# Ridge attention with rank-8 projection: thin bases as rows, the residual norm on VectorE, and the same streams in a new order

## The chip, the core and the metric

One core of one Trainium2 chip runs the whole program. The core has TensorE (PE), which multiplies matrices into the eight PSUM banks; VectorE (DVE), ScalarE (ACT) and GpSimd (POOL), which work on SBUF, the first two also on PSUM; SyncE (SP), which only issues DMAs here; and 16 DMA engines. The metric is the device time of one execution in microseconds, lower is better.

## The reference, cut to what matters

Shapes: x is 4 x 1024 x 256, there are 16 heads of 64, chunks of 128 rows (32 chunks), rank 8, a hidden layer of 1024. `step` runs over the chunks of one head, with `U0` the first 8 columns of the identity and two rounds of the loop. x is normalized, attended (with a residual of its own), added, and then passed through a feed-forward part with binarized weights.

```python
def step(S, qkv):
    Qc, Kc, Vc = qkv
    G = Kc.T @ Kc + RIDGE_EPS * I
    W = jnp.linalg.solve(G, Kc.T @ Vc)
    U = U0
    for _ in range(POWER_K):
        U, _ = jnp.linalg.qr(W @ U)
    Wr = U @ (U.T @ W)
    S_new = DECAY_ALPHA * S + Wr
    out = SCALE * (Qc @ S_new)
    return (S_new, out)
...
x = x + _L0_attn_ref(_layernorm(x, axis=-1), L0_attn_ln_g, L0_attn_ln_b, L0_attn_Wq, L0_attn_Wk, L0_attn_Wv, L0_attn_Wo)
x = x + _L0_ffn_ref(_layernorm(x, axis=-1), L0_ffn_w1, L0_ffn_b1, L0_ffn_w2, L0_ffn_b2)
```

## The kernel before, in words

The kernel is one program without run-time loops. Each engine has its own instruction list, worked in order, and the engines meet in semaphores. `plan()` makes the list `ORDER` of steps once, as Python, from tables of costs in microseconds (`PE_WEIGHT`, `ACT_WEIGHT`, `DVE_WEIGHT`, `LOAD`); every engine walks through `ORDER` and issues its part of each step. `plan()` also gives every step its PSUM bank (one or two, `BANKS`), and a step waits until the bank's former step is drained. `follows` and `frees` say which steps must have ended or have been placed before a step. The steps come in streams: loads for the solves, two Schur streams, the main stream, the tail, the lead (solves) and the turns. At each point the first stream in this list whose head can start within 0.25 us is taken.

The work is in 32 chunks c (eight to a batch), 16 pairs of chunks e, and 32 turns r, one for each chunk.

- Prologue: x comes in nine groups (1, 3, then 4 chunks). DVE makes the statistics and `xhat` (the product of both norms); POOL makes `rstd`, and also the residual: a second rstd in `first`, four subtract-multiplies into `lng` (L629), an add (L632), a store to `res_d`. Between groups POOL clears `rr` (group 3) and `lt` (group 4). ACT's `place_eyes`, right after step FB, waits for these two memsets.
- Main stream per chunk: T (transpose of xhat, L1137), KA, KB, VA, VB (projections of keys and values, L1146), G (Gram matrices, L1168; ACT copies them and SP stores them to `gc_d`). Weights of the feed-forward part (FA, FT, FB) and QT go between them.
- DVE sweeps: the leading 32x32 half of all 128 Gram matrices of a batch is inverted in 32 pivots (L1013, L1018, L1024), loaded and stored by POOL (SLOAD, SSTORE). There are eight sweeps, two per batch: sweep (0, b) of the leading halves, then sweep (1, b) of the Schur complements.
- Schur streams per pair: LC (loads by SP, after sweep (0, b) is stored), SP (L1198), SX (L1211), SV (L1224).
- Lead per pair: LS and LU (loads after sweep (1, b) is stored), S (L1236), U (L1246; ACT copies it to `cu` in two halves, L846), W for each chunk (L1259; ACT copies it to `ww`, L853).
- Tail per pair: Y (basis, L1272: W's transpose times its first 8 columns), Z (L1284: W times the basis, L1290: the basis' own Gram matrix), BQ and BO (factors for queries and output, L1299). Y and Z come out as 8 columns per head; ACT copies them into the block layouts `y2` and `zt`, two instructions each. A small 8x8 inverse per batch (MLOAD, SML on DVE, MSTORE, MI, MB) follows.
- Turns: LF, LR (loads), NB (L1323), AU (L1330; DVE decays the state, L1073), AT (L1337; DVE adds the residual and makes statistics, POOL `rs3`), X3 (DVE: x3, its fp16 high part and the low part, L1092 to L1097), Y3 (PE transposes both parts, L1349; ACT casts to `y3t`), HID (L1361), GE0, GE1 (ACT: gelu), LO0, LO1 (POOL), OUT (L1371; DVE finishes, SP stores).

## Time and profile before

| | |
|---|---|
| median of 2 runs | 1015.29 us (1013.66 to 1016.93) |
| the profiled execution | 1011.54 us, its span 1009.7 us |
| PE busy | 845.0 us (84%), mean granted clock 0.882 of full |
| DVE / ACT / POOL busy | 618.3 (61%) / 478.7 (47%) / 270.1 us (27%) |
| instructions | 35682, of them 15626 PE matmul records |
| DMA | 116.60 MB; 149184 of 214297 packets under 512 B |

In the page's 40 slices of 25 us the clock stands at 9 tenths or full in most of the first 400 us and in the last 100, and at 5 to 8 tenths in most slices between. "Idle before, releaser" is the time that an engine stood before a group of instructions and what ended it; "issue" means that the profile shows nothing that it waited for.

### The profile page before, as it was taken

How to read it: one execution, taken by the hardware profiler on the slowest of the kernel's cores; microseconds unless marked ns; L12 is line 12 of the kernel's file. 1: busy time of each engine (PE TensorE's matmuls, PEld its weight loads, DVE VectorE, ACT ScalarE, POOL GpSimd, SP SyncE). 2: the span in 40 equal slices, each digit the busy share in tenths (PEclk: the TensorE clock that was granted, in tenths of full speed). 3: DMA queues.
4: the chain of work that ended last, by engine and by line, in shares of the span. 5: the costliest groups of instructions: out<-in, count | busy, mean ns of one | idle time of the engine just before them, and what ended most of it. 6: DMA issues, size and time to landing. Idle time of an engine off the chain costs nothing.

```text
span 1009.7 us, 35682 instructions
## 1 busy us (share of the span) xinstructions
PE 845.0 (84%) x15626; PEld 589.5 (58%) x15626; DVE 618.3 (61%) x1294; ACT 478.7 (47%) x940; POOL 270.1 (27%) x314
## 2 busy tenths in 40 slices
PE   5969999579988999777878957788698688968996
PEld 2535555345555555665657755566576576756765
DVE  2222298299990799997072873989977411076664
ACT  2844444245444454333333354556454344547675
POOL 7999300101000200001010122545211201234544
PEclk9989999689989999856787987989687878889999
DMA  8533312663464726685334664312543544122210
GB/s 303 166 117 128 105 53 72 158 158 104 128 164 118 182 85 159 165 206 116 80 84 102 164 155 107 101 54 74 136 100 80 149 92 110 49 66 74 74 54 27
DMA packets 214297, 116.60 MB, mean 115 GB/s; under 512 B 149184, under 2 KB 200768, under 8 KB 213120
## 3 DMA queue, kind: packets, MB, share of 16 engines
q1 hardware_dynamic: 208672, 93.10, 36.1%
q0 software_dynamic: 5472, 21.24, 6.5%
q8 instruction: 124, 2.03, 0.8%
q14 instruction: 29, 0.24, 0.1%
HBM read 61.22 MB, written 53.08 MB: 113 GB/s over the span
## 4 chain that ended last, share of the span: by engine, by line
PE 52%; issue 14%; DVE 7%; DMA 6%; ACT 4%; POOL 3%; SPq 3%; POOLq 0%; DVEq 0%; ACTq 0%
PE psum L1146 12%; PE psum L1299 7%; PE psum L1259 4%; PE psum L1272 4%; PE psum L1371 3%; PE psum L1168 3%; DMA schur_mem<-lead_d 3%; PE psum L1224 2%; PE psum L1284 2%; PE psum L1361 2%; PE psum L1337 2%; PE psum L1246 2%; PE psum L1198 2%; PE psum L1211 2%; POOL hsplit L718 2%
## 5 line engine op out<-in xcount | busy, mean ns | idle before, releaser
L1146 PE MATMUL psum<-wkv,xhat 128*128 128x512 f32 x512 | 245.9, 632 | 10.5 <-ACT xhat L788 10.5
L1018 DVE SCALAR_TENSOR_TENSOR outer<-sweep_mem,rd 128x992 f32<-128x992 f32 (+30 forms) x248 | 192.3, 775 | 8.7
L1024 DVE TENSOR_TENSOR sweep_mem<-sweep_mem,outer 128x992 f32<-128x992 f32 (+30 forms) x248 | 180.9, 729 | 8.5
L1146 PEld LDWEIGHTS psum<-wkv,xhat 128*128 128x128 f32 x512 | 99.0, 201 | 126.0 <-issue 116.0
L796 ACT COPY kv<-psum 128x512 f32<-128x512 f32 x128 | 75.0, 586 | 133.9 <-PE psum L1146 133.8
L718 POOL TENSOR_TENSOR hsplit<-ht,hsplit 128x512 f16<-128x512 f32 x64 | 77.0, 1205 | 194.1 <-ACT hsplit L908 194.0
L903 ACT ACTIVATE ht<-psum,b1c,alpha 128x128 f32<-128x128 f32 x256 | 96.7, 461 | 43.9 <-PE psum L1361 43.9
L1371 PE MATMUL psum<-s2t,hsplit 128*128 128x256 f16 x512 | 66.7, 287 | 2.9 <-POOL hsplit L718 2.9
L1361 PEld LDWEIGHTS psum<-y3t,s1t 128*128 128x128 f16 x1024 | 58.8, 99 | 13.2 <-issue 11.7
L1361 PE MATMUL psum<-y3t,s1t 128*128 128x128 f16 x1024 | 64.2, 222 | 1.4 <-issue 1.4
L1168 PE MATMUL psum<-kv 128*64 128x128 f32 x1024 | 64.2, 279 | 0.0
L1371 PEld LDWEIGHTS psum<-s2t,hsplit 128*128 128x128 f16 x512 | 52.1, 103 | 16.0 <-issue 4.1
L1168 PEld LDWEIGHTS psum<-kv 128*64 128x64 f32 x1024 | 56.3, 138 | 4.6 <-issue 4.2
L1259 PE MATMUL psum<-cu,rr 64*64 64x64 f32 x1024 | 40.0, 251 | 17.5 <-ACT cu L846 14.0
L1073 DVE SCALAR_TENSOR_TENSOR state<-state,psum 128x512 f32<-128x512 f32 x28 | 19.1, 682 | 51.5 <-PE psum L1330 51.5
L1272 PE MATMUL psum<-ww 64*64 64x8 f32 x1024 | 39.7, 212 | 12.7 <-ACT ww L853 7.4
L1259 PEld LDWEIGHTS psum<-cu,rr 64*64 64x64 f32 x1024 | 34.8, 161 | 23.6 <-issue 23.4
L1337 PE MATMUL psum<-state,xhat 128*128 128x256 f32 x128 | 39.2, 433 | 11.0 <-DVE state L1073 10.5
L1299 PE MATMUL psum<-wqt,y 128*32 128x256 f32 x512 | 47.8, 530 | 0.2 <-issue 0.2
L1272 PEld LDWEIGHTS psum<-ww 64*64 64x64 f32 x1024 | 38.1, 156 | 16.2 <-issue 15.6
L1198 PE MATMUL psum<-schur_mem 32*32 32x32 f32 x1024 | 22.8, 203 | 29.0 <-DMA schur_mem<-lead_d 27.7
L1013 DVE RECIPROCAL rd<-sweep_mem 128x1 f32<-128x1 f32 x256 | 41.6, 163 | 7.5
(126 smaller groups left out, 1339.2 us busy)
## 6 DMA issues: line engine op xcount, KB each, us to landing
gc_d<-gc SPq DMA_DIRECT2D x32, 512.0 KB, 3.3
schur_mem<-gc_d SPq DMA_DIRECT2D x32, 384.0 KB, 5.3
f_d<-fac SPq DMA_DIRECT2D x16, 512.0 KB, 3.7
fl<-f_d SPq DMA_DIRECT2D x32, 256.0 KB, 2.6
sv_d<-sv SPq DMA_DIRECT2D x16, 384.0 KB, 3.1
lead_d<-sweep_mem POOLq DMA_DIRECT2D x4, 1024.0 KB, 5.7
schur_mem<-lead_d SPq DMA_DIRECT2D x32, 128.0 KB, 5.1
r_d<-pt SPq DMA_DIRECT2D x16, 256.0 KB, 2.1
```

The lines of the kernel that those rows point to most:

```text
L718: nc.gpsimd.tensor_tensor(hsplit[:, r % 2, 1, t].rearrange("p t r -> p (t r)"), ht[:, BANK * n:BANK * (n + 1)], hsplit[:, r % 2, 0, t].rea ...
L796: nc.scalar.copy(kv[:, n, BANK * half:BANK * (half + 1)], place(step, c)).then_inc(drain(step, c), 1)
L903: nc.scalar.activation(ht[:, P * t:P * (t + 1)], place("HID", r)[:, P * t:P * (t + 1)], ACT.Gelu, scale=alpha1[:, t:t + 1], bias=b1c[:, t: ...
L1018: V.scalar_tensor_tensor(out=tile, in0=a[:, t, t + 1:HALF].unsqueeze(2).broadcast_to([P, m, HALF]), scalar=rd[:, t:t + 1], in1=a[:, t, t + ...
L1024: V.tensor_tensor(rest, rest, tile, ALU.subtract).then_inc(swept, 1)
L1146: ins = mm(dst[:], xnt[:, c, t], wkv[:, n, t, BANK * half:BANK * (half + 1)], start=t == 0, stop=t == KT - 1)
L1168: ins = mm(dst[side(a), P * h:P * (h + 1)], kv[:, 0, cols], kv[:, :, cols], start=True, stop=True)
L1259: ins = mm(dst[side(a ^ n), at:at + HD], u if turned else r, r if turned else u, start=True, stop=True)
L1272: ins = mm(dst[side(a), at:at + RANK], ww[side(a), c, 8 * n + 4 + q], ww[side(a), c, 8 * n + q, 0:RANK], start=True, stop=True)
L1299: ins = mm(dst[rows(q), DM * c:DM * (c + 1)], columns(thin, c, q, n), weights[:, 2 * q + n], start=n == 0, stop=n == 1)
L1361: ins = mm(dst[:, P * t:P * (t + 1)], s1t[:, k, P * t:P * (t + 1)], y3t[:, part, k], start=k + part == 0, stop=k + part == KT)
L1371: ins = mm(dst[:, 0:DM], hsplit[:, r % 2, part, t], s2t[:, t], start=t + part == 0, stop=t + part == FT)
```

## The change

1. Y gives rows: the 8 columns of W are now the stationary operand and W's transpose moves (64 columns), so a head's basis comes out as 8 rows of 64. ACT copies the rows into a new tile `thin`; the new step YT transposes `thin` with four 128x128 transposes; ACT copies the result into `y2` in four pieces. Z's products turn likewise, with the new step ZT. `wo` is loaded in four DMAs, in the layout that ZT leaves.
2. The residual norm of the prologue goes from POOL to DVE; POOL keeps two pows, the loads and the stores. The memsets stay between groups.
3. Y3 transposes the 32-bit x3 (two transposes); ACT casts the high part from PSUM, DVE subtracts it from PSUM for the low part. `x3split` goes.
4. Costs and due times in the planner change; the loop that takes the next step is rewritten. `mprod` shares memory with `outer`, with two waits on DVE for it.

```diff
-BANKS = dict(T=1, KA=1, KB=1, VA=1, VB=1, G=2, FT=2, FB=1, QT=1, SP=1, SX=1, SV=2, S=1, U=2, W=2, Y=1, Z=2, BQ=1, BO=1,
+BANKS = dict(T=1, KA=1, KB=1, VA=1, VB=1, G=2, FT=2, FB=1, QT=1, SP=1, SX=1, SV=2, S=1, U=2, W=2, Y=2, YT=1, Z=2, ZT=1, BQ=1, BO=1,
...
-                 W=1.05, Y=1.0, Z=.95, BQ=1.8, BO=1.8, NB=.5, AU=.9, AT=.95, Y3=.4, HID=1.9, OUT=1.8)
+                 W=1.1, Y=.8, YT=.45, Z=1.2, ZT=.45, BQ=1.87, BO=1.87, NB=.57, AU=.95, AT=.95, Y3=.35, HID=1.87, OUT=1.85)
...
-LOAD = dict(LC=6.0, LS=6.0, LU=5.0, LF=4.0)
+LOAD = dict(LC=7.5, LS=7.5, LU=6.0, LF=5.0)
...
-                staged.append((j, now["pe"] + 6.0))
+                staged.append((j, now["pe"] + 10.5))
...
-    tail = every("Y", "Z", "BQ", "BO")
+    tail = every("Y", "YT", "Z", "BQ", "ZT", "BO")
...
-        heads = [stream for stream in streams if stream and stream[0][0] in BANKS]
...
-        k = next(i for i, t in enumerate(starts) if t <= now["pe"] + .25)
-        put(*heads[k].pop(0))
+        able = [stream for stream in streams if stream and stream[0][0] in BANKS
+                and can_start(*stream[0]) <= now["pe"] + .25]
...
+        stream = able[0]
+        put(*stream.pop(0))
...
             for g, size in enumerate(GROUPS):
                 n = g % 2
-                pool.wait_ge(spread_ready, g + 1)
+                pool.wait_ge(spread_ready, 2 * g + 2)
...
+                for m in range(2):
+                    nc.gpsimd.tensor_tensor(rstd[:, m, 0:size], spread[:, m, 0:size], half_neg[:, 0:size], ALU.pow
+                                            ).then_inc(rstd_ready, 1)
...
-                for k in range(size):
-                    nc.gpsimd.tensor_scalar(lng[:, n, k], xg[:, n, k], mv[:, n, k, 0:1], first[:, 1, k:k + 1],
-                                            ALU.subtract, ALU.mult).then_inc(hat1_done, 1)
-                pool.wait_ge(hat1_done, FIRST[g] + size)
-                nc.gpsimd.tensor_tensor(lng[:, n, 0:size], lng[:, n, 0:size], xg[:, n, 0:size], ALU.add).then_inc(res_ready, 1)
...
+                dve.wait_ge(rstd_ready, 2 * g + 2)
                 for k in range(size):
+                    link(V.tensor_scalar(lng[:, n, k], xg[:, n, k], mv[:, k, 0:1], rstd[:, 1, k:k + 1], ALU.subtract, ALU.mult))
                 settle()
+                V.tensor_tensor(lng[:, n, 0:size], lng[:, n, 0:size], xg[:, n, 0:size], ALU.add).then_inc(res_ready, 1)
...
+            def thin_rows(step, e):
+                src = pieces(place(step, e), BANK)[:, :, 0:4 * HD].rearrange("p b (c n e) -> p c b n e", c=2, n=2)
+                for c in range(2):
+                    dst = thin[:, c].rearrange("p (n b e) -> p b n e", n=2, b=2)
+                    ins = nc.scalar.copy(dst, src[:, c])
+                ins.then_inc(drain(step, e), 1)
...
+            def turned_rows(step, e, thin_columns):
...
                 for a in range(2):
+                    for n in range(2):
+                        ins = nc.scalar.copy(dst[side(a), :, n, :, 2 * n + a], src[side(a), :, n])
...
-            def basis(e):
+            def basis_rows(e):
...
-                                ins = mm(dst[side(a), at:at + RANK], ww[side(a), c, 8 * n + 4 + q],
-                                         ww[side(a), c, 8 * n + q, 0:RANK], start=True, stop=True)
+                                ins = mm(dst[o:o + RANK, at:at + HD], ww[side(b), c, 8 * n + q, 0:RANK],
+                                         ww[side(b), c, 8 * n + 4 + q], start=True, stop=True)
...
+            def turn_rows(step, e, rows_step):
+                dst = begin(step, e)
+                pe.wait_ge(*is_drained(rows_step, e))
+                for c in range(2):
+                    for n in range(2):
+                        at = P * (2 * c + n)
+                        ins = nc.tensor.transpose(dst[:, at:at + P], thin[:, c, P * n:P * (n + 1)], ident[:])
...
-                nc.scalar.copy(y3t[:].rearrange("p a t r -> p (a t r)"), place("Y3", r)).then_inc(drain("Y3", r), 1)
+                nc.scalar.copy(y3t[:, 0].rearrange("p t r -> p (t r)"), place("Y3", r)[:, 0:DM]).then_inc(y3_high, 1)
...
-                V.tensor_scalar(x3split[:, 0], x2, mv3[:, 0:1], rs3[:], ALU.subtract, ALU.mult).then_inc(ln3_step, 1)
-                dve.wait_ge(ln3_step, 4 * r + 4)
-                V.tensor_tensor(x3split[:, 1], x3, x3split[:, 0], ALU.subtract).then_inc(x3_ready, 1)
+                V.tensor_scalar(x3, x2, mv3[:, 0:1], rs3[:], ALU.subtract, ALU.mult).then_inc(x3_ready, 1)
+
+            def turned(r):
...
+                V.tensor_tensor(y3t[:, 1].rearrange("p t r -> p (t r)"), place("Y3", r)[:, 0:DM],
+                                y3t[:, 0].rearrange("p t r -> p (t r)"), ALU.subtract).then_inc(drain("Y3", r), 1)
```

**Three places in the order.** The rows show an engine's instructions as the program issues them; line numbers are those of each version.

PE from chunk 15's last transpose to the first crosses, before (L1137 is T, L1168 G, L1198 SP, L1146 projections of two matmuls each, L1211 SX):

```order
L1137 MATMUL psum<-ident,xhat 128x128 x2
L1168 MATMUL psum<-kv 64x128 x16
L1146 MATMUL psum<-wkv,xhat 128x512 x8
L1137 MATMUL psum<-ident,xhat 128x128 x2
L1168 MATMUL psum<-kv 64x128 x16
L1198 MATMUL psum<-schur_mem 32x32 x32
L1146 MATMUL psum<-wkv,xhat 128x512 x2
L1211 MATMUL psum<-schur_mem,pt 32x32 x2
```

The same place now (L1171 is T, L1202 G, L1180 projections, L1232 SP, L1188 and L1191 QT, L1245 SX):

```order
L1171 MATMUL psum<-ident,xhat 128x128 x2
L1202 MATMUL psum<-kv 64x128 x16
L1180 MATMUL psum<-wkv,xhat 128x512 x6
L1232 MATMUL psum<-schur_mem 32x32 x32
L1188 MATMUL psum<-ident,ww 128x128
L1191 MATMUL psum<-ident,ww 64x128 x2
```

Before, SP of pair 0 stands right behind G of chunk 15; now three projections of chunk 16 stand between them, and QT comes before the crosses.

PE in pair 4, before, from Y to the first W of the next pair (L1272 is Y, L1236 S of the next pair, L1284 and L1290 Z, L1299 BQ and BO, L1246 U, L1259 W):

```order
L1272 MATMUL psum<-ww 64x8 x32
L1236 MATMUL psum<-lps 32x32 x32
L1284 MATMUL psum<-y,ww 64x8 x32
L1290 MATMUL psum<-y 32x32 x16
L1299 MATMUL psum<-wqt,y 32x256 x16
L1299 MATMUL psum<-wo,zt 32x256 x16
L1246 MATMUL psum<-vv,st 32x64 x32
L1259 MATMUL psum<-cu,rr 64x64 x4
L1259 MATMUL psum<-rr,cu 64x64 x4
```

The same pair now, up to BO (L1306 is Y, L1270 S, L1316 YT and ZT, L1280 U, L1326 and L1332 Z, L1342 BQ and BO, L1293 W, of which each chunk has 8 such rows):

```order
L1306 MATMUL psum<-ww 8x64 x32
L1270 MATMUL psum<-lps 32x32 x32
L1316 MATMUL psum<-ident,thin 128x128 x4
L1280 MATMUL psum<-vv,st 32x64 x32
L1326 MATMUL psum<-y 32x32 x16
L1332 MATMUL psum<-ww,y 8x64 x32
L1342 MATMUL psum<-wqt,y 32x256 x16
L1293 MATMUL psum<-cu,rr 64x64 x4
...
L1316 MATMUL psum<-ident,thin 128x128 x4
...
L1342 MATMUL psum<-wo,zt 32x256 x16
```

U moved from the end of the pair to a place ahead of Z, the next pair's W lie on both sides of ZT, and BO, which stood before U, now stands between W and the next Y.

POOL in group 4 of the prologue, before (L615 and L622 are the two pows, L629 and L632 the residual, L596 and L637 load and store):

```order
L615 TENSOR_TENSOR rstd<-spread,half_neg 128x4
L619 TENSOR_SCALAR first<-mv 128x4
L622 TENSOR_TENSOR first<-first,half_neg 128x4
L629 TENSOR_SCALAR sweep_mem<-sweep_mem,mv,first 128x256 x4
L632 TENSOR_TENSOR sweep_mem<-sweep_mem 128x1024
L596 DMA sweep_mem<-in_L_attn_x_dram 128x4x256
L637 DMA res_d<-sweep_mem 128x4x256
L644 MEMSET lt 128x512
```

The same group now (L618 are both pows, L600 and L623 load and store):

```order
L618 TENSOR_TENSOR rstd<-spread,half_neg 128x4 x2
L600 DMA sweep_mem<-in_L_attn_x_dram 128x4x256
L623 DMA res_d<-sweep_mem 128x4x256
L630 MEMSET lt 128x512
L618 TENSOR_TENSOR rstd<-spread,half_neg 128x4 x2
```

The residual's arithmetic left POOL; the memset still follows group 4's store.

## Rows read from the trace of the kernel before

**Rows 1.** Timeline, 50 to 64 us: start, duration, engine, line, operation [idle <-releaser].
```profile
50.85 4.85 POOL L629 TENSOR_SCALAR sweep_mem<-sweep_mem,mv,first 128x256 f32<-128x256 f32 x4 [0.17 <-issue]
53.74 0.38 PE L1137 MATMUL psum<-ident,xhat 128*128 128x128 f32 x2
55.78 2.34 POOL L632 TENSOR_TENSOR sweep_mem<-sweep_mem 128x1024 f32<-128x1024 f32 x1
60.03 0.54 POOL L644 MEMSET lt<- 128x512 f32 x1
60.66 0.62 ACT L755 COPY rr<-ident 32x512 f32<-32x512 f32 x1 [6.29 <-POOL lt L644]
63.93 1.19 PE L1146 MATMUL psum<-wkv,xhat 128*128 128x512 f32 x1 [7.91 <-ACT xhat L788]
```

**Rows 2.** Timeline, 176 to 200 us.
```profile
182.81 0.63 SPq L553 DMA_DIRECT2D gc_d<-gc  x1
186.87 1.92 PE L1198 MATMUL psum<-schur_mem 32*32 32x32 f32 x64 [10.82 <-DMA schur_mem<-lead_d]
188.71 3.78 PE L1146 MATMUL psum<-wkv,xhat 128*128 128x512 f32 x4
```

**Rows 3.** Stages: length, busy PE, PEld, DVE, ACT, POOL; clock; DMA share, GB/s.
```profile
187.00:198.00 11.00, 11.00 (x201) 6.32 (x200) 2.97 (x5) 3.64 (x7) 2.83 (x3) 0.52 0.71 160
401.00:467.00 66.00, 49.31 (x1737) 40.02 (x1738) 62.21 (x111) 24.71 (x43) 3.39 (x4) 0.69 0.66 158
467.00:551.00 84.00, 64.59 (x2069) 51.20 (x2060) 31.08 (x77) 29.87 (x53) 8.01 (x15) 0.72 0.47 101
578.00:718.00 140.00, 103.19 (x1816) 80.68 (x1807) 108.68 (x226) 76.34 (x170) 54.67 (x61) 0.88 0.38 104
718.00:882.00 164.00, 140.85 (x4122) 111.50 (x4123) 72.41 (x159) 73.53 (x145) 24.02 (x35) 0.80 0.40 97
```

**Rows 4.** Timeline of PE, 509 to 536 us, one pair.
```profile
515.83 2.04 PE L1272 MATMUL psum<-ww 64*64 64x8 f32 x64 [1.21 <-ACT ww L853]
...
527.39 1.10 PE L1246 MATMUL psum<-vv,st 32*32 32x64 f32 x64
...
534.79 1.45 PE L1272 MATMUL psum<-ww 64*64 64x8 f32 x24 [1.20 <-ACT ww L853]
```

**Rows 5.** Waits over the run: us in total, times, longest us.
```profile
PE psum L1349 <- DVE x3split L1097: 25.0, 21, 7.2
PE psum L1259 <- ACT cu L846: 14.0, 6, 2.3
PE psum L1211 <- issue: 13.7, 9, 4.0
PE psum L1272 <- ACT ww L853: 7.4, 7, 1.2
...
DVE sweep_mem L1010 <- DMA sweep_mem<-gc_d: 71.4, 3, 30.1
```

**Rows 6.** Groups by line: busy us, mean ns | idle before, releasers.
```profile
L1097 DVE TENSOR_TENSOR x3split<-x,x3split 128x256 f16<-128x256 f32 x32 | 13.6, 425 | 1.1
L888 ACT COPY nb<-psum 128x256 f32<-128x256 f32 x32 | 11.9, 373 | 25.6 <-PE psum L1323 25.3
L998 DVE TENSOR_SCALAR xhat<-sweep_mem,mv,rstd 128x256 f32<-128x256 f32 x32 | 11.1, 409 | 52.4 <-POOL rstd L615 52.4
L870 ACT COPY ms<-psum 128x64 f32<-128x64 f32 x16 | 3.4, 212 | 23.9 <-PE psum L1290 23.9
```

**Rows 7.** Timeline of PE, 567 to 579 us, at a clock near full.
```profile
570.51 2.04 PE L1272 MATMUL psum<-ww 64*64 64x8 f32 x64
572.48 1.13 PE L1337 MATMUL psum<-state,xhat 128*128 128x256 f32 x4
573.54 1.11 PE L1284 MATMUL psum<-y,ww 64*64 64x8 f32 x64
...
574.86 1.95 PE L1299 MATMUL psum<-wqt,y 128*32 128x256 f32 x32
576.59 1.95 PE L1299 MATMUL psum<-wo,zt 128*32 128x256 f32 x32
```

More of the change, by code:

```diff
@@ L120, in advance_dve @@
                 which, b = sweep_order[j]
-                at["swept", which, b] = now["dve"] + 5.0
+                at["swept", which, b] = now["dve"] + 6.0
                 if which == 0:
@@ L167, in put @@
                 end = now["act"] + .15
+                if step in DVE_WEIGHT:
+                    now["dve"] = max(now["dve"], end) + DVE_WEIGHT[step]
+                    end = now["dve"] + .15
             elif step == "HID":
@@ L243, in plan, with pause @@
     streams = loads + schur + [main, tail, lead, turn]
+    def pause():
+        now["pe"] += .25
+        advance_dve()
+        for b in small_done:
+            at["small", b] = small_done[b]
     while any(streams):
@@ L246, in plan @@
             settle(stream)
-        heads = [stream for stream in streams if stream and stream[0][0] in BANKS]
-        if not heads:
-            now["pe"] += .25
-            advance_dve()
-            for b in small_done:
-                at["small", b] = small_done[b]
-            continue
-        starts = [can_start(*stream[0]) for stream in heads]
-        first = min(starts)
-        if first > now["pe"] + .25:
-            now["pe"] += .25
-            advance_dve()
-            for b in small_done:
-                at["small", b] = small_done[b]
-            continue
-        k = next(i for i, t in enumerate(starts) if t <= now["pe"] + .25)
-        put(*heads[k].pop(0))
+        able = [stream for stream in streams if stream and stream[0][0] in BANKS
+                and can_start(*stream[0]) <= now["pe"] + .25]
+        if not able:
+            pause()
+            continue
+        stream = able[0]
+        put(*stream.pop(0))
     return order, sweep_order, where, before
@@ L356, in build @@
         ms = sb("ms", [P, 2, HALF])
+        thin = sb("thin", [P, 2, 4 * HD])
         fac = sb("fac", [P, 2, 2 * DM])
@@ L647, in _ @@
                     nc.gpsimd.memset(zt[:], 0.0).then_inc(cleared, 1)
+                    nc.gpsimd.memset(thin[:], 0.0).then_inc(cleared, 1)
             def load_sweep(j):
@@ L946, in _ @@
                 elif step == "Y":
+                    basis_rows(c)
+                elif step == "YT":
                     basis(c)
@@ L949, in _ @@
                     products(c)
+                elif step == "ZT":
+                    product_columns(c)
                 elif step == "BQ":
@@ L1117, in _ @@
                     third_norm(c)
+                elif step == "Y3":
+                    turned(c)
                 elif step == "OUT":
@@ L1290, in products @@
                             ins = mm(dst[rows(q), at:at + HALF], y, y, start=n == 0, stop=n == 1)
+                for c in range(2):
+                    for n in range(2):
+                        for q in range(QUADS):
+                            for b in range(2):
+                                o, at, u = HALF * q, BANK * b + HD * (2 * c + n), RANK * (2 * n + b)
+                                ins = mm(dst[o:o + RANK, at:at + HD], columns(y2, c, q, n)[side(b), u:u + RANK],
+                                         ww[side(b), c, 8 * n + q], start=True, stop=True)
                 ins.then_inc(fill("Z", e), 1)
@@ L1341, in turn @@
             def turn(r):
-                if r == 0:
-                    pe.wait_ge(eye16_done, 1)
                 dst = begin("Y3", r)
                 pe.wait_ge(x3_ready, r + 1)
-                for part in range(2):
-                    for t in range(KT):
-                        at = P * (2 * part + t)
-                        ins = mm(dst[:, at:at + P], x3split[:, part, P * t:P * (t + 1)], ident16[:], start=True, stop=True)
+                for t in range(KT):
+                    ins = nc.tensor.transpose(dst[:, P * t:P * (t + 1)], x3[:, P * t:P * (t + 1)], ident[:])
                 ins.then_inc(fill("Y3", r), 1)
@@ L1406, in _ @@
                 elif step == "Y":
-                    basis(c)
+                    basis_rows(c)
+                elif step == "YT":
+                    turn_rows("YT", c, "Y")
                 elif step == "Z":
                     products(c)
+                elif step == "ZT":
+                    turn_rows("ZT", c, "Z")
                 elif step == "BQ":
```

140 lines of the change are left out of this document (70 added, 70 removed).

## Prediction

> **What bounds the kernel now.** I read the busy time by stage first, then the waits by engine, then the timeline at the places that they name. In every long stage TensorE (PE) holds the end, but with three different losses. *First*, PE starts chunk 4's projections at 63.93 after idling for 7.91 us [rows 1]. ScalarE (ACT) stood 6.29 us before a copy into `rr`, for a memset of `lt` that GpSimd (POOL) issued only at 60.03, behind group 4's residual norm: four instructions of 4.85 us together and an add of 2.34 [rows 1]. *Second*, PE stands from 176.05 to 186.87, 10.82 us, for the first swept blocks; the projection behind that takes 3.78 us for four matmul records [rows 2], and in the 11 us from 187 the mean granted clock is 0.52, near 1.2 GHz, with PE busy all of them [rows 3]. *Third*, in the stages where chunk pairs are solved PE is neither full nor fast: 49.31 of 66 us busy at clock 0.69, 64.59 of 84 at 0.72, 140.85 of 164 at 0.80 [rows 3]. Busy time times clock tells what that work would take at 2.4 GHz: 34.0, 46.5 and 112.7 us. So 32.0, 37.5 and 51.3 us of these stages are lost to waits and to the lower clock. One pair, from one Y to the next, takes 18.96 us [rows 4]. In it PE stops twice with a releaser: up to 2.3 us before W, for ACT's copies into `cu`, and 1.2 us before Y, for ACT's copies into `ww`; over the run 14.0 and 7.4 us, and 13.7 more at the Schur crosses with no visible cause ("issue") [rows 5]. VectorE (DVE) runs close beside PE. Before three sweeps it idles 71.4 us for Gram blocks that PE makes late, 30.1 at one of them [rows 5]; in 578 to 718 it is busy 108.68 of 140 us [rows 3], and there both engines count.
>
> **What each part costs or gives.** The loop that picks the next step is written shorter but picks as before: the first stream in the list whose head can start within 0.25 us. The order moves because steps, weights and due times change.
>
> *The residual norm goes from POOL to DVE.* For a group of four, POOL loses 4.85 and 2.34 us [rows 1]. DVE gains four subtract-multiplies at 0.41 and one add of 1024 columns, at most four times the 0.425 of a 256-column tensor-tensor [rows 6]: 3.3 us, at a time when no sweep runs. The two were side by side before and now stand in a row, so a group gets some 3 to 4 us shorter rather than 7, and in five groups the memset of `lt` moves from 60.03 to about 45. PE comes there at about 54, when T of chunk 4 ends (53.74 and 0.38) [rows 1]: **-7.9 us**. If DVE took 2 us more a group, this cover would be gone; the bounds are 0 and -7.9.
>
> *The first Schur step.* Sweep 0 was held by the last residual store and by Gram 7; both come earlier, the Gram by 7.9, and I put the sweep 11 us earlier. In the new order three more projections stand between G15 and SP0; one took 3.78 us at half clock [rows 2], so 1.9 at full. G15 ends at 168, PE is at SP0 at 173.8, and the blocks land 11 earlier than 186.87, at about 175.8: a gap of 2 instead of 10.82, **-9 us**, and of the 11 us at 0.52 about **-5**. In the SP queue the store of G15's Gram stood behind the load for SP0 and went out at 182.81 [rows 2]; it moves up alike, and so does sweep 1, which reads it. Batch 2's Gram comes some 20 us earlier, and so sweep 3, which waited 30.1. DVE thus moves up with PE and is not the bound ahead of 500 us.
>
> *Y and Z with rows out instead of columns.* Y was 32 matmuls with 64 stationary columns and 8 moving ones, 1.97 us from its start to the next step's [rows 7]. Now 8 are stationary and 64 move, and the four column groups alternate. No row shows that shape. Nearest is U (32 stationary, 64 moving, as many matmuls) at 1.10 us [rows 4]; the bounds are half of that and the old 1.97; I take 1.1. Z was 1.32 in all [rows 7] and keeps its count: unchanged, by the same bounds ±0.9. New are YT and ZT, four 128x128 transposes each, where two take 0.38 [rows 1]: 0.5 to 0.76, I take 0.55. The work is then +0.2 us a pair.
>
> *Changes of tile shape.* Between steps of one shape the next starts 0.22 us ahead of the previous end (574.86 and 1.95 against 576.59), between different shapes 0.07 (570.51 and 2.04 against 572.48) [rows 7]. The new order has about 6 more changes a pair, 0.1 to 0.15 us each: +0.6, some 10 us over 16 pairs. The Trainium skill, page "TensorEngine Tiling (Array Packing)", section Key Properties, says that changing the tiling mode, not just the tile, drains the TensorE; this speaks against weaving more shapes into each other, and the trace agrees that a change costs something. Priced by that rule, as an estimate with the whole 0.22 us of overlap lost each time, it would be 21 us, and the sum below 11 us worse.
>
> *ACT.* Per pair the rows of Y and of Z now take two copies of 128x256 each (0.373, as `nb`) and their columns four copies of 64 elements each (0.212, as `ms`) [rows 6], 3.2 us; what goes are four copies of 128 elements, between the same two rows, about 0.26 each. So +2.2 us. ACT is busy 29.87 of 84 us in 467 to 551 [rows 3], 7.3 a pair, and comes to 9.5, below PE's 12, so it stays hidden while other matmuls lie beside the copies. There the new order matters: U now stands ahead of Z and BQ, which cover `cu`'s copies (1.3 and 1.7 us against the wait of 2.3); BO stands between the last W and the next Y; S, U and W stand between Y, YT, Z and ZT. Walking through a pair with these durations I find PE idle for about 0.3 of 12.2 us. I allow 2 more for what such a walk leaves out, so a pair takes near 14 instead of 19 to 20.
>
> *Sum for the pairs.* 467 to 551 (four pairs and a little): of 37.5 lost, 10 stay, work +3: **-24**. 718 to 882 (eight pairs, four to five turns): of 51.3 lost, 24 stay, since sweep 7 and the small inverses still hold something, work +6: **-21**. 401 to 467, held by loads and "issue": **-4**.
>
> *The turns.* DVE drops x3's two split operations (the second 0.425 [rows 6], the first alike) for one subtraction of that size; PE does two transposes for four matmuls, 0.38 [rows 1] either way. x3 comes 0.85 earlier, which removes part of the 25.0 us that Y3 waited for it [rows 5], but AT behind it still waits for the state. I take **-9** of these 25, most of it in 578 to 718, where DVE is near full; the bounds are 0 and -25. The low part of HID's input now comes from DVE behind ACT's cast; AT, OUT and NB lie between Y3 and its HID and cover it, and without them it would cost 0.8 us a turn.
>
> Sum: 7.9 + 9 + 5 + 24 + 21 + 4 + 9 = 80 us off the profiled execution's 1011.5 (span 1009.7 and 1.8 around it; the two runs' median is 1015.3): **931 us**.
>
> **Rivals.**
> *The clock stays low.* The stops at W and Y go, but the "issue" stops may come more densely, as the same instructions fall in less time. A pair of 11.9 us of work at a clock of 0.72 takes 16.5, and at 0.69, as in 401 to 467, 17.2: 2 to 3 us less than now, so -30 over 12 pairs where I have -49; with half of the turns' gain lost too, about 960. For it: the 11 us right after a stop ran at 0.52 [rows 3]. Against: most stops with a releaser go.
> *Only the prologue's gain.* If the sweeps set the pace from 500 us on (DVE 108.68 of 140 us), PE arrives earlier at the same waits: -22 and little more, about 988.
> *Slower: the chain Y, YT, Z, ZT lies bare.* ACT works strictly in order. If its `cu` copies get ahead of the columns of YT or the rows of Z, PE stands at ZT and BO as it now does at W. Bare, the chain adds 0.75 + 0.55 + 0.85 twice to a pair, 4.3 us, and 69 over 16 pairs; with the waits at W and Y left as well, 69 - 22 = +47: about 1058. It turns the sign from 1.4 us bare a pair on, where it has eaten the 22.
> *Better.* The clock near 1 in all pairs and no stops: another 34 us (the 10 and 24 that I left), about 897.
>
> **How the numbers follow.** Forecast (905 to 950) 0.42; clock stays low (950 to 980) 0.24; prologue only (980 to 1000) 0.12; in between (1000 to 1036) 0.07; slower, 0.06; better (below 905) 0.09. The likeliest is 931. Leaving out 1 in 10 at either end gives 895 to 990, which takes in the bounds of the memset's cover and of the shape changes. A measurement of this kernel can tell about 2% from no change, that is under 995 or over 1036: three quarters of "prologue only" are under 995, so faster 0.84, same 0.10, slower 0.06.
>
> **What would show it.** Right: the 7.91 us at chunk 4 gone and the 10.82 at SP0 near 2; sweep 1 at about 184 and sweep 3 at about 313; pairs at 13 to 14 us; waits of W for `cu` and of Y for `ww` near zero; clock above 0.85 in the pair stages; Y at 1.1 us. Wrong: ACT over 85% busy in a pair with BO or ZT waiting for it; YT or ZT at over 0.8; pair stages under 0.75 of clock; a sweep that waits for nothing but the previous one while PE stands.

## The result, and the profile after

The changed kernel takes 949.89 us in the median of 11 runs (940.73 to 955.08), against 1013.59 us of the kernel before beside it (10 runs): a ratio of 0.936, 95% interval 0.932 to 0.941. The ratio is that of the means and leaves out one run (955.08 us) that fell in a slower state. The median is 19 us above the forecast of 931 and inside the range of 895 to 990. The profiled execution has a span of 949.8 us for 1009.7.

Where the 60 us of the span come from, by the start of one step in both timelines, beside what I had put down for that stretch:

| stretch | before | after | forecast | measured |
|---|---|---|---|---|
| start to the last projection (VB31) | 399.5 | 369.5 | -22 | -30.0 |
| VB31 to Y2 | 76.8 | 74.0 | -4 | -2.8 |
| Y2 to BO7 (pairs 2 to 7) | 100.3 | 93.5 | -24 | -6.8 |
| BO7 to S8 (turns) | 141.5 | 131.4 | -9 (turns) | -10.1 |
| S8 to BO15 (pairs 8 to 15) | 161.4 | 148.9 | -21 | -12.5 |
| BO15 to the last OUT | 124.3 | 125.8 | (in the 9) | +1.6 |

The prologue gave 8 us more than I said and the pairs 26 us less. First the prologue, in the timeline of the changed kernel, answering [rows 1] and [rows 2] (start, duration, engine, line, operation):

```profile
41.75 0.55 POOL L630 MEMSET lt<- 128x512 f32 x1
...
54.84 0.62 ACT L742 COPY rr<-ident 32x512 f32<-32x512 f32 x1
...
58.11 1.96 PE L1180 MATMUL psum<-wkv,xhat 128*128 128x512 f32 x4 [1.64 <-ACT xhat L775]
...
173.59 1.20 PE L1232 MATMUL psum<-schur_mem 32*32 32x32 f32 x64
```

The memset of `lt` is issued at 41.75 instead of 60.03, the copy into `rr` no longer stands, and PE's stop at chunk 4 is 1.64 us instead of 7.91. The first Schur step comes at 173.59 with no wait for the swept blocks, where it stood 10.82 us, and takes 1.20 us for 1.92.

The stages, answering [rows 3] (length, busy PE, PEld, DVE, ACT, POOL with instructions, granted clock, DMA share, GB/s):

```profile
58.00:174.00 116.00, 115.89 (x638) 62.23 (x639) 61.16 (x124) 51.17 (x88) 10.37 (x12) 1.00 0.34 103
174.00:186.00 12.00, 11.33 (x358) 8.39 (x352) 4.38 (x7) 7.51 (x13) 2.83 (x3) 1.00 0.61 170
...
370.00:430.00 60.00, 42.92 (x1705) 34.36 (x1703) 56.44 (x105) 26.42 (x52) 3.39 (x4) 0.72 0.66 178
430.00:507.00 77.00, 60.02 (x2163) 40.74 (x2167) 40.43 (x99) 36.55 (x90) 8.08 (x15) 0.84 0.47 108
507.00:537.00 30.00, 24.43 (x790) 16.12 (x779) 10.38 (x18) 14.18 (x42) 2.12 (x5) 0.94 0.53 144
537.00:660.00 123.00, 99.30 (x1818) 79.01 (x1816) 98.12 (x220) 74.40 (x171) 52.55 (x63) 0.91 0.37 108
660.00:668.00 8.00, 0.00 (x0) 0.00 (x0) 7.76 (x8) 0.00 (x0) 1.86 (x2) 0.50 0.65 202
668.00:817.00 149.00, 122.53 (x4139) 91.66 (x4140) 65.36 (x147) 81.33 (x203) 18.76 (x27) 0.92 0.44 105
```

Behind the first Schur step the clock is 1.00 for 0.52. In the pair stages from 430 us on it is 0.84 to 0.94, for 0.72 and 0.80; in the first one, 370 to 430, it is 0.72, for 0.69. And PE still idles there: 17 of 77 us from 430, and 26.5 of 149 from 668. From 660 to 668 it does nothing at all while DVE works.

What PE waits for, answering [rows 5] (us in total, times, longest):

```profile
PE psum L1270 <- DMA vv<-sv_d: 14.9, 1, 14.9
PE psum L1245 <- issue: 14.0, 8, 3.8
PE psum L1342 <- issue: 13.8, 8, 3.4
PE psum L1332 <- issue: 10.8, 6, 2.3
PE psum L1280 <- issue: 6.9, 7, 2.3
...
PE psum L1232 <- DMA schur_mem<-lead_d: 4.6, 2, 3.4
...
PE psum L1293 <- ACT cu L833: 2.3, 1, 2.3
...
PE psum L1306 <- ACT ww L840: 1.8, 2, 1.2
```

The stops of W for `cu` fell from 14.0 to 2.3 us and those of Y for `ww` from 7.4 to 1.8, as forecast. In their place stand stops that the profile lays to nothing: all rows that end in "issue", the ones left out here too, make 40.0 us in 29 stops before and 56.5 in 39 after. And step S of pair 8 (L1270) waits 14.9 us for what sweep 6 leaves.

One pair on PE, answering [rows 4] and [rows 7]:

```profile
493.33 0.82 PE L1306 MATMUL psum<-ww 64*8 64x64 f32 x64
494.08 0.75 PE L1270 MATMUL psum<-lps 32*32 32x32 f32 x64
494.98 0.63 PE L1316 MATMUL psum<-ident,thin 128*128 128x128 f32 x4
495.53 0.75 PE L1280 MATMUL psum<-vv,st 32*32 32x64 f32 x37
497.05 0.63 PE L1280 MATMUL psum<-vv,st 32*32 32x64 f32 x27 [0.77 <-issue]
497.62 0.46 PE L1326 MATMUL psum<-y 128*32 128x32 f32 x32
498.00 0.82 PE L1332 MATMUL psum<-ww,y 64*8 64x64 f32 x64
498.75 0.63 PE L1342 MATMUL psum<-wqt,y 128*32 128x256 f32 x4
501.27 3.03 PE L1342 MATMUL psum<-wqt,y 128*32 128x256 f32 x28 [1.90 <-issue]
...
509.42 0.82 PE L1306 MATMUL psum<-ww 64*8 64x64 f32 x64
```

This pair takes 16.1 us, and pairs 2 to 5 take 16.5 each (Y2 at 443.6, Y6 at 509.4), where they took 19.4 and I forecast 14. Both stops fall in the middle of a step, U after 37 records and BQ after 4, where no operand can be new: the kernel lets a step wait for its operands ahead of its first matmul only. Y is 0.82 us (forecast 1.1), YT 0.63 (0.55).

The new ACT copies, Y and Z with rows out and the norm on DVE, by line, answering [rows 6] (busy us, mean ns | idle before):

```profile
L854 ACT COPY thin<-psum 128x256 f32<-128x256 f32 x64 | 20.8, 380 | 6.9 <-PE psum L1306 6.2
L1332 PE MATMUL psum<-ww,y 64*8 64x64 f32 x1024 | 15.6, 236 | 10.8 <-issue 10.8
L1306 PE MATMUL psum<-ww 64*8 64x64 f32 x1024 | 14.8, 229 | 4.3 <-issue 2.5 <-ACT ww L840 1.8
L1018 DVE TENSOR_SCALAR sweep_mem<-sweep_mem,mv,rstd 128x256 f32<-128x256 f32 x32 | 11.1, 406 | 0.1
L870 ACT COPY y<-psum 64x64 f32<-64x64 f32 x64 | 10.1, 206 | 8.7 <-PE psum L1316 8.5
```

The copies and the norm cost what I took from other rows: 380 ns (373), 206 (212), and 406 for the norm on DVE (409).

### The profile page after: what moved, and what is told of

Read it like the earlier page. It is cut to its first block, busy times and chain, and to the rows that moved or that the text cites. A ratio compares the mean times of both kernels' runs of the same rounds, so it can differ in the third digit from the quotient of the medians.

```text
span 949.8 us, 36112 instructions
## 1 busy us (share of the span) xinstructions
PE 803.0 (85%) x15690; PEld 545.2 (57%) x15690; DVE 621.0 (65%) x1312; ACT 494.7 (52%) x1068; POOL 206.3 (22%) x265
## 4 chain that ended last, share of the span: by engine, by line
PE 70%; issue 11%; ACT 6%; DVE 5%; DMA 4%; SPq 2%; POOL 2%; POOLq 0%; DVEq 0%; ACTq 0%
PE psum L1180 23%; PE psum L1342 7%; PE psum L1202 6%; PE psum L1400 5%; PE psum L1410 4%; PE psum L1293 4%; PE psum L1380 3%; PE psum L1258 2%; PE psum L1280 2%; PE psum L1232 2%; PE psum L1245 2%; PE psum L1316 2%; ACT ht L910 2%; PE psum L1373 2%; PE psum L1366 1%
## 5 line engine op out<-in xcount | busy, mean ns | idle before, releaser
L1180 PE MATMUL psum<-wkv,xhat 128*128 128x512 f32 x512 | 235.7, 609 | 4.3 <-ACT xhat L775 4.3
L1047 DVE TENSOR_TENSOR sweep_mem<-sweep_mem,outer 128x992 f32<-128x992 f32 (+30 forms) x248 | 173.8, 701 | 8.6
L1180 PEld LDWEIGHTS psum<-wkv,xhat 128*128 128x128 f32 x512 | 95.0, 193 | 112.5 <-issue 108.7
L1410 PE MATMUL psum<-s2t,hsplit 128*128 128x256 f16 x512 | 64.8, 282 | 2.7 <-POOL hsplit L705 2.7
L1400 PEld LDWEIGHTS psum<-y3t,s1t 128*128 128x128 f16 x1024 | 59.6, 100 | 12.6 <-issue 12.2
L1202 PE MATMUL psum<-kv 128*64 128x128 f32 x1024 | 64.7, 280 | 0.0
L1380 PE MATMUL psum<-state,xhat 128*128 128x256 f32 x128 | 37.3, 416 | 27.5 <-DVE state L1100 26.1
L1202 PEld LDWEIGHTS psum<-kv 128*64 128x64 f32 x1024 | 56.8, 140 | 4.9 <-issue 4.0
L1410 PEld LDWEIGHTS psum<-s2t,hsplit 128*128 128x128 f16 x512 | 51.1, 101 | 14.7 <-issue 2.9
L1342 PE MATMUL psum<-wqt,y 128*32 128x256 f32 x512 | 41.3, 449 | 9.2 <-issue 9.2
L1100 DVE SCALAR_TENSOR_TENSOR state<-state,psum 128x512 f32<-128x512 f32 x28 | 19.2, 684 | 44.5 <-PE psum L1373 44.4
L889 ACT COPY fac<-psum 128x512 f32<-128x512 f32 x32 | 18.7, 585 | 52.6 <-PE psum L1342 52.6
L788 ACT COPY gc<-psum 128x1024 f32<-128x1024 f32 x32 | 32.4, 1012 | 25.3 <-PE psum L1202 25.3
L840 ACT COPY ww<-psum 128x1024 f32<-128x1024 f32 x32 | 32.3, 1013 | 22.0 <-PE psum L1293 21.2
L1293 PE MATMUL psum<-cu,rr 64*64 64x64 f32 x1024 | 37.7, 240 | 6.8 <-DMA cu<-gc_d 3.9
```

Source lines behind the costliest of these rows:

```text
L1047: V.tensor_tensor(rest, rest, tile, ALU.subtract).then_inc(swept, 1)
L1180: ins = mm(dst[:], xnt[:, c, t], wkv[:, n, t, BANK * half:BANK * (half + 1)], start=t == 0, stop=t == KT - 1)
L1202: ins = mm(dst[side(a), P * h:P * (h + 1)], kv[:, 0, cols], kv[:, :, cols], start=True, stop=True)
L1293: ins = mm(dst[side(a ^ n), at:at + HD], u if turned else r, r if turned else u, start=True, stop=True)
L1342: ins = mm(dst[rows(q), DM * c:DM * (c + 1)], columns(thin, c, q, n), weights[:, 2 * q + n], start=n == 0, stop=n == 1)
L1380: ins = mm(dst[:, 0:DM], xnt[:, TURNS[r], t], state[:, r % 2, DM * t:DM * (t + 1)], start=t == 0, stop=t == KT - 1)
```

## The experiments

Two questions were open: what the "issue" stops are, and how much of the change each part brings. A theory came from the page's table of DMA queues (packets, MB, share of 16 engines' span):

```profile
q8 instruction: 125, 2.05, 0.9%
```

**The norm alone, and Y and Z in columns again.** The first is the kernel before with one part of the change; the second is the changed kernel without YT, ZT and the row form.

```diff
-                nc.gpsimd.tensor_tensor(lng[:, n, 0:size], lng[:, n, 0:size], xg[:, n, 0:size], ALU.add).then_inc(res_ready, 1)
+                V.tensor_tensor(lng[:, n, 0:size], lng[:, n, 0:size], xg[:, n, 0:size], ALU.add).then_inc(res_ready, 1)
```

> The kernel before, with one part of the change: the residual norm moves from GpSimd to VectorE; planner numbers, order and all other steps as before. My theory (the prologue's terms): chunk 4 starts 6 to 8 us earlier, the 10.8 us before the first Schur step shrink, and as nothing ahead of 400 us then holds the rest back, all of it stays: 22 to 30 us faster than before, near 987. Rival 1 (the sweeps set the pace later on): the gain is lost in waits for sweeps before 720 us, total within 8 us of before. Rival 2 (the memset's cover fails, VectorE is 2 us a group too slow): chunk 4 still starts near 63 us and the total is at most 12 us better.

Measured: 987.15 us, ratio 0.974 (0.969 to 0.979). Chunk 4 starts at 57.4, VB31 at 382.3, S8 at 686.6 for 718.1, and the last OUT is 29 us earlier. The theory holds, rivals 1 and 2 fall. In the same order as before, the norm's move alone brings 2.6 of the change's 6.4%. At VB31 it is 17 of the 30 us; the other 13 come with the rest of the change.

```diff
-    tail = every("Y", "YT", "Z", "BQ", "ZT", "BO")
+    tail = every("Y", "Z", "BQ", "BO")
```

> The changed kernel without one part: Y and Z again put columns out (64 stationary, 8 moving), with no YT and ZT and with Wo in its old layout; norm, turns and planner numbers as changed. Theory A (the rows and the order with more steps between W and Y are what shortens a pair from 19.4 to 16.5 us): the stops of W for cu and of Y for ww come back, 2 to 3 us a pair, and the time is 965 to 985. Theory B (a pair is now held by how fast TensorE's instructions arrive, and columns need 480 matmuls a pair where rows need 488): within 6 us of the changed kernel, 944 to 956.

Measured: 960.12 us in the median, ratio 0.939 (0.933 to 0.945), which can't be told from the changed kernel's 0.936. Yet the stops are back, and so is the length of a pair: 19.6 us from Y2 to Y6.

```profile
PE psum L1239 <- DMA vv<-sv_d: 16.4, 4, 12.6
PE psum L1262 <- ACT cu L826: 15.9, 8, 2.3
...
PE psum L1275 <- ACT ww L833: 8.6, 8, 1.2
```

The clock falls back too: 0.73 from 430 to 507 us, for 0.84 in the changed kernel. So theory A is right about the pair. The total lies between what A (965 to 985) and B (944 to 956) said. The reason stands in the timelines: BO7 is 9 us later than in the changed kernel (546.4 for 537.1), but S8 starts at 669.5 for 668.5. Both wait there for sweep 6. What pairs 2 to 7 gain by the rows is lost at that wait.

**Fewer and more instructions for the same columns.** In the first, one matmul with 16 stationary and 128 moving columns takes both halves n of a quad in Y and in Z (for this `ww` and `y2` hold the halves interleaved). In the second, BQ and BO are cut in two. The order of steps is that of the changed kernel in both.

```diff
-                    for n in range(2):
...
-                                ins = mm(dst[o:o + RANK, at:at + HD], ww[side(b), c, 8 * n + q, 0:RANK],
-                                         ww[side(b), c, 8 * n + 4 + q], start=True, stop=True)
+                            o, at = HALF * q, BANK * b + 2 * HD * c
+                            ins = mm(dst[o:o + 2 * RANK, at:at + 2 * HD], ww_flat[side(b), c, P * q:P * q + 2 * RANK],
+                                     ww_pairs[side(b), c, :, 4 + q], start=True, stop=True)
```

> The changed kernel with 64 matmuls fewer in a pair (424 for 488) and the same columns moved: Y and Z take the two halves n of a quad in one matmul with 16 stationary and 128 moving columns, where there were two of 8 and 64. The order is the same. Theory fetch (TensorE stops because its instructions come at no more than 256 in about 3.5 us): 128 instructions of 976 go, worth up to 1.75 us a pair; the stops without a releaser fall by half or more, and the time falls by 8 to 25 us, to 925 to 942. Rival (the stops come from transfers of data that hold the same queues, or from semaphores): the number of stops stays, the time is within 3 us of 950.

> The changed kernel with 64 matmuls more in a pair (552 for 488) and the same columns moved: BQ and BO take each 256 moving columns as two matmuls of 128. The order is the same. Theory fetch: 128 instructions more a pair, up to 1.75 us; more stops without a releaser, and 8 to 28 us slower than the changed kernel, 958 to 978. Rival: only the matmuls' own overhead, BQ and BO near 2.0 us in place of 1.93 each, within 4 us of 950.

Measured: 921.42 us with fewer, ratio 0.910 (0.905 to 0.914), and 969.59 with more, ratio 0.953 (0.946 to 0.960). Both go as the fetch theory says, the first by a little more than it said. In order of instructions a pair:

| instructions a pair | a pair, Y2 to Y6 | "issue" stops in the run | time |
|---|---|---|---|
| 848 (fewer) | 13.9 us | 41.8 us in 37 | 921.4 |
| 976 (changed kernel) | 16.5 us | 56.5 us in 39 | 949.9 |
| 1104 (more) | 17.7 us | 76.0 us in 54 | 969.6 |

For 256 instructions that is 4.2, 4.3 and 4.1 us; with columns out (960 instructions), where ACT's stops came back, it was 5.2. The number of stops fell less with fewer instructions than I expected (by two, not by half); their sum fell by 14.7 us. A pair in the version with fewer:

```profile
479.47 0.67 PE L1320 MATMUL psum<-ww 64*16 64x128 f32 x32
...
482.50 1.08 PE L1295 MATMUL psum<-vv,st 32*32 32x64 f32 x59 [0.60 <-issue]
...
486.23 1.92 PE L1356 MATMUL psum<-wqt,y 128*32 128x256 f32 x28 [1.08 <-issue]
...
492.85 0.67 PE L1320 MATMUL psum<-ww 64*16 64x128 f32 x32
```

The same two places stop for 0.60 and 1.08 us, where the pair above stopped for 0.77 and 1.90. Y itself is only 0.15 us shorter. So the 2.6 us a pair are mostly not the matmuls' own. Here the gain of the first pairs is not lost: BO7 and S8 both come 22 us earlier than in the changed kernel (515.1 and 646.6).

**The fetch by itself.** Small matmuls that depend on nothing were put ahead of the first step and behind the last.

```diff
+            def small_matmuls():
+                for i in range(1536):
+                    sl = rows(i % QUADS)
+                    mm(psum[sl, 0:HALF], ident[sl, sl], ident[sl, sl], start=True, stop=True)
```

> The changed kernel with 1536 small matmuls (32x32 by 32 columns, four column groups in turn, from the identity) added ahead of its first step, where the loads of the start run, and 1536 more behind its last, where no transfer of data is left. Each block is 3072 instructions of TensorE, 12 fetches of 256. Theory fetch rate: 12 fetches at 3.4 to 3.7 us also in the block behind the end, so 40 to 45 us there, and about as much in the block ahead. Rival contention (data on the same queues slows the fetches): the block behind the end runs at the matmuls' own pace, 64 of this form in 0.75 us as in step S, 18 us in all, and only the block ahead takes 40 or more. Total time is about 950 plus the two blocks, less about 9 us of idle time at the start.

Measured: 1133.41 us. Each block is twice what I reckoned, 6144 instructions and 24 fetches, since a 32-bit matmul is two records, each with a weight load. The timeline of PE, first in the block ahead (11 to 32 us), then in the block behind the end (from 1050 us):

```profile
11.89 1.92 PE L1417 MATMUL psum<-ident 32*32 32x32 f32 x128 [5.04 <-issue]
17.81 1.93 PE L1417 MATMUL psum<-ident 32*32 32x32 f32 x128 [4.00 <-issue]
25.37 1.93 PE L1417 MATMUL psum<-ident 32*32 32x32 f32 x128 [5.64 <-issue]
31.02 1.19 PE L1417 MATMUL psum<-ident 32*32 32x32 f32 x73 [3.72 <-issue]
...
1050.68 1.28 PE L1417 MATMUL psum<-ident 32*32 32x32 f32 x128 [2.14 <-issue]
1054.43 1.93 PE L1417 MATMUL psum<-ident 32*32 32x32 f32 x128 [2.47 <-issue]
...
1096.62 1.93 PE L1417 MATMUL psum<-ident 32*32 32x32 f32 x128 [1.54 <-issue]
1100.10 1.93 PE L1417 MATMUL psum<-ident 32*32 32x32 f32 x128 [1.54 <-issue]
```

and the two stretches by windows:

```profile
11.90:31.00 19.10, 5.77 (x384) 5.38 (x384) 13.64 (x49) 0.00 (x0) 9.36 (x11) 1.00 1.06 334
1096.60:1111.00 14.40, 7.72 (x512) 7.17 (x512) 0.00 (x0) 0.00 (x0) 0.00 (x0) 0.50 0.02 5
```

At the start of each block PE runs longer without a stop (223 and 212 records); from then on it runs exactly 128 matmul records and 128 loads, 256 instructions, and then stops. With the data queues idle (share 0.02, 5 GB/s) a block of 256 comes 3.5 to 4.0 us after the one before, most of them 3.48; the rival, which had only traffic slow the fetches, falls. The pace is not that of the matmuls: at 1050.68, at a granted clock of 1.00, a block runs in 1.28 us, from 1054.43 on, at 0.50, in 1.93, and the next one comes 3.75 and 3.47 us after its start. With the queues full (334 GB/s) it comes every 5.7 to 7.6 us, so traffic slows the fetches too. (The clock of the first stretch is not measured: in this run its records begin 114.9 us after the start.) By the faster pace, 976 instructions need 13.3 us a pair and 848 need 11.5. The 11.9 us of work that I had reckoned for a changed pair are less than the first.

**The turns and the numbers of the planner undone**, each alone, in the changed kernel.

```diff
-                V.tensor_scalar(x3, x2, mv3[:, 0:1], rs3[:], ALU.subtract, ALU.mult).then_inc(x3_ready, 1)
+                V.tensor_scalar(x3split[:, 0], x2, mv3[:, 0:1], rs3[:], ALU.subtract, ALU.mult).then_inc(ln3_step, 1)
...
+                V.tensor_tensor(x3split[:, 1], x3, x3split[:, 0], ALU.subtract).then_inc(x3_ready, 1)
```

> The changed kernel without one part: x3 is split into its two halves on VectorE before PE turns it, as in the kernel before (four matmuls of Y3 for two transposes, two more VectorE operations ahead of Y3). My theory (the turns' term of 9 us): 5 to 12 us slower than the changed kernel, 955 to 962, with Y3 waiting 15 to 25 us in all again. Rival (what Y3 no longer waits, AT waits for the state behind it, which took 26.1 us in the changed kernel and 10.5 before): within 4 us of 950.

Measured: 960.27 us, ratio 0.944 (0.937 to 0.950): 0.8% above the changed kernel, but the two intervals overlap, and the order of steps differs as well. Y3 waits 14.5 us again (2.4 with the change). S8 starts at 670.4 for 668.5, and BO15 to the last OUT takes 130.7 us for 125.8.

```diff
-LOAD = dict(LC=7.5, LS=7.5, LU=6.0, LF=5.0)
+LOAD = dict(LC=6.0, LS=6.0, LU=5.0, LF=4.0)
```

> The changed kernel's instructions, ordered by the planner with the weights, starting points, load times and due times of before (those of Y, YT, Z, ZT and of the two new VectorE steps stay, as there are no old ones). Theory (the order that the new numbers give is part of the gain: later due times keep steps from standing ahead of their loads): 5 to 15 us slower than the changed kernel, 955 to 965. Rival (the order follows from which steps there are, the numbers matter little): within 4 us of 950.

Measured: 961.83 us, ratio 0.944 (0.939 to 0.949). The theory's 5 to 15 us fit; the rival's 4 are less likely, not excluded.

**The stop before S8, and an order that counts fetches.** VectorE takes its work in the order that the planner wrote. In the changed kernel it stands with pivots of a sweep queued behind:

```profile
DVE state L1097 <- PE psum L1373: 48.1, 3, 32.3
...
DVE mrd L1063 <- DMA msw<-m_d: 39.6, 3, 33.3
```

The 33.3 us are one stop, from 444.0 to 477.3, in the middle of sweep 5: the first small inverse waits for the products `ms` of pair 3 (step Z, stored to `m_d` from 470.3 on), and the sweep's last 18 pivots, which need nothing but the earlier ones, stand behind it. Of the 48.1 us another 15.1 fall into sweep 6, until 524.9, ahead of the first turn's state; the 32.3 come later, until 791.7. Sweep 5 takes 95.0 us where an undisturbed one takes 54.6, so sweep 6 starts at 507 and ends at 659. The stop at the first inverse is not new. It stood in the kernel before:

```profile
DVE mrd L1039 <- DMA msw<-m_d: 45.5, 3, 35.9
```

In the changed kernel the planner had put few pivots ahead of that inverse. By its weights a pair takes 12.4 us (Y2 done at 405.4, Y6 at 454.9 by its own reckoning), not the 16.5 measured. Five runs follow from this.

```diff
-DVE_BEHIND = 1.2
+DVE_BEHIND = 2.0
```

> The kernel with 64 matmuls fewer in a pair (e3_fewer) and one number changed: the planner deals VectorE's pivots out up to 2.0 us ahead of TensorE instead of 1.2, so that the pivots of sweep 6 stand earlier among the turns. In e3_fewer TensorE idles 15.0 us before step S of pair 8 for that sweep. Theory (this stop is lost time): it shrinks by 10 us or more and 5 to 10 us of the total go with it, 911 to 917. Rival (VectorE is as good as full there, so what the sweep gains the turns lose): the stop shrinks, but the time stays within 4 us of 921.

Measured: 918.50 us, ratio 0.901 (0.895 to 0.907), beside 0.910 (0.905 to 0.914): the intervals touch. S8 starts 12.6 us earlier, but S12 comes 1 us later and the last OUT 6 earlier. The rival is nearer: pushing pivots ahead by one number moves the loss.

The next two, from the version with fewer instructions as well, let the planner count instructions:

```diff
-            now["pe"] = can_start(step, c) + PE_WEIGHT[step]
+            begun = can_start(step, c)
+            stock = fetched_by(begun)
+            took = max(PE_WEIGHT[step], (INSTRUCTIONS[step] - stock) / FETCH_RATE)
...
-        stream = able[0]
+        stream = next((s for s in able if not runs_dry(*s[0])), able[0])
```

> The kernel with 64 matmuls fewer in a pair and pivots dealt up to 2.0 us ahead (e8_pivots_first), with a planner that also keeps count of TensorE's fetched instructions: 73 come in a us, at most 256 lie ready, a step lasts at least until its own have come, and among the steps that can start it prefers one that doesn't run dry. Theory (what is left of the stops without a releaser can be filled with steps that have few instructions, the turns and projections): 3 to 10 us below 918.5. Rival (in the pair stages every ready step is rich in instructions, there is nothing to fill with): within 4 us of 918.5.

> As e9_fetch_choice, with slower fetches in the planner's count (65 a us, 200 ready) and pivots dealt up to 1.2 us ahead, as in e3_fewer. Theory: 3 to 10 us below the 921.4 of e3_fewer. Rival: within 4 us of it, or slower where the planner holds steps back that could have run.

Measured: 905.86 us, ratio 0.894 (0.885 to 0.904), which can't be told from the 0.901 of the run before, and 895.63, ratio 0.886 (0.881 to 0.891). The two differ in three numbers of the planner (pace, instructions ready, pivots ahead), which were not tried apart. The second is the fastest kernel here, 5% below the changed one. It gains 2.3 points on the version with fewer instructions, more than the 3 to 10 us that I gave it. The window of pairs 8 to 15 in it:

```profile
607.60:762.50 154.90, 145.22 (x3961) 109.14 (x3960) 92.03 (x198) 108.90 (x273) 41.90 (x49) 0.98 0.46 118
```

PE is busy 94% of the stretch at clock 0.98 (82% at 0.92 in the changed kernel), as turns now stand between the pairs. Sweep 5 takes 54.6 us undisturbed, and in the whole run step S waits 1.0 us for what sweeps leave.

> The changed kernel, instruction for instruction (488 matmuls a pair), with only the planner's count of fetched instructions added (70 a us, 200 ready) and with it a new order; pivots dealt 1.2 us ahead as in the changed kernel. Theory (the order wastes fetch time: instruction-rich steps stand together and then turns without them): a good part of the 26 us between e3_fewer and e10_fetch_choice_slow comes from the order alone, 925 to 940. Rival (filling works only where a pair needs fewer instructions): within 5 us of 950.

Measured: 913.14 us, ratio 0.897 (0.892 to 0.901). The changed kernel's own instructions in another order, with no other edit, are 4.0 points faster. The theory holds, by more than it said. The waits of DVE and the last stretch of pairs in it:

```profile
DVE mrd L1077 <- DMA msw<-m_d: 21.8, 3, 14.8
...
606.12:785.02 178.90, 158.18 (x4584) 120.97 (x4583) 94.25 (x212) 114.78 (x289) 46.65 (x56) 0.97 0.43 107
```

The long stop of the first inverse is 14.8 us at most instead of 33.3, sweep 6 ends at 586 instead of 659, and S8 starts at 606.1 instead of 668.5, although BO7 is 25 us later (562.5). Of the 39.6 us that the span lost, the "issue" stops gave 6.3 (56.5 to 50.2 us), the waits with a releaser 20.1 (86.3 to 66.2) and PE's busy time 13.2 (803.0 to 789.8, at a mean clock of 0.943 for 0.926). So most of this gain is not that stops were filled. I read it as the planner's clock come nearer to the real one, with VectorE's work in a better order; that is not shown apart, as the run changes both the planner's durations and its choice of the next step.

> e10_fetch_choice_slow with pivots dealt up to 1.6 us ahead instead of 1.2. Theory (sweeps 6 and 7 still hold pairs back): 3 to 8 us below 895.6. Rival (with the pairs spread among the turns nothing waits for sweep 6 any more): within 4 us.

Measured: 907.68 us, ratio 0.891 (0.888 to 0.895), not faster than 0.886. This theory falls.

## Why the forecast was right and where it was wrong

- *The memset's stop* (-7.9): chunk 4 starts 5.8 us earlier (1.64 us of the stop are left) and Gram 7 7.7 us. Right in kind, 2 us too large at chunk 4; the norm alone shows the cause.
- *The first Schur step* (-9 and -5): the 10.82 us are gone and the clock behind is 1.00. Right in kind; SP0 starts at 173.59 for the 175.8 forecast. Over the whole prologue I was 8 us low. I had counted the low clock behind one stop only (behind the one at chunk 4 it was 0.84 from 64 to 76 us, too). From chunk 4 to VB31 PE is busy 301.6 us at a mean clock of 0.98, where it was 312.2 at 0.94: 10.6 us less, where I had 5. And it idles 9.9 us for 23.3: 13.4 less, where I had 9.
- *Y and Z in rows*: Y 0.82 us for 1.1, YT 0.63 for 0.55, the copies as priced. The next step starts 0.07 us ahead of Y's end (494.08 against 494.15), which is the price of a change of shape that I took. The Trainium skill, page "TensorEngine Tiling (Array Packing)", section Key Properties, says that a changed tiling mode drains the TensorE; these rows agree that a change costs some overlap, but not all 0.22 us of it.
- *Sum for the pairs* (-24 and -21): **this step failed**, "I allow 2 more for what such a walk leaves out, so a pair takes near 14". The stops at W and Y went as forecast, but a pair takes 16.5 us: the walk through it with durations of steps had no row for the arrival of instructions. 976 instructions at the 3.48 us that a block of 256 takes are 13.3 us; in pairs 2 to 5 the packets of the instruction queue start every 4.4 us on average (15 in 65.9 us), and why not faster stays open. With 848 instructions the same order does take 13.9 us, and the total comes to 921. The pairs gave 6.8 and 12.5 us.
- *Where the gain of the first pairs goes*: also missed. I named sweeps 1 and 3 and held that DVE "is not the bound ahead of 500 us". Sweep 1 came at 181.4 (184 forecast) and sweep 3 at 302.6 (313), but sweep 5 was held 33.3 us by the first small inverse (35.9 before, which I left out), sweep 6 ended at 659, and S8 waited 14.9 us. With Y and Z in columns, BO7 is 9 us later and S8 only 1 us. One of my signs of being wrong thus came: sweeps 6 and 7 start right behind the sweep before, while PE stands until 668.5.
- *The turns* (-9): undoing them costs about 8 us (0.8%), not clear of the noise. I had most of it from 578 to 718 us, but S8 waits for sweep 6 with or without it; more of it shows behind BO15. Y3's wait fell from 25.0 to 2.4 us, and AT's for the state at L1100 rose from 10.5 to 26.1, as I had said of AT.
- *The rivals*: the first said that "issue" stops come more densely, and put a pair at 16.5 us. The length is that and the stops are as it said (56.5 us for 40.0); but the clock rose, to 0.84 and more from 430 us on, where its name had it stay at 0.72. The second, that sweeps set the pace from 500 us on, came in part: at S8, but pairs 8 to 15 still gave 12.5 us. The slower one did not come: the `ms` part of Z waits 4.9 us in all for `y`, ACT is busy 52%.
- *The total* is in the range partly by luck: the prologue gave 8 us more than forecast and the pairs 26 less.

## What to carry to other kernels

Count the instructions of a dense stretch beside its work: here 256 of them needed 3.5 us with idle data queues and 4.1 to 4.3 in the pairs, so a stage of many small matmuls was held by their number, and one wider matmul for two narrow ones was worth more than its own duration shows. A stop of PE with no releaser in the middle of a step, beside a packet of the instruction queue, is the sign. And where a planner lays out another engine's work by its own clock, look at that clock first: a stage that takes a third longer than planned puts waits ahead of work that was ready, and a gain ahead of such a wait can be lost there (9 us at BO7 became 1 at S8 with columns for rows; with fewer instructions, 22 stayed 22).
